# A gated cross-attention and expert block: another order of the lead-in

## The diff under test

The slots now begin at -4. What the slots -13 to -5 held is written out ahead of them, engine by engine. The second unit's tiles are projected into the four banks of the scores (`big`) and turned in the two banks of the outputs; the context's keys are projected right behind the first unit's tiles, into `tv` and `pj`, and normed in two halves; the first values go to `pj` and `tv` in turn; the copies for GpSimd's low parts lie in `p_lo` and no longer in `p`. The 8 maxima of unit 0 come in a row, with the context's values and the first values between them. The weights' low parts are made in 11 pieces, in the order of use. The normalisation of the second batch starts in slot -3 and its rows are turned in slot 1 (before: slots -7 and -3). The mask row is one copy per batch, broadcast in the matmul's operand.

```diff
-        FIRST, LAST = -13, SLOTS + 4
+        FIRST, LAST = -4, SLOTS + 4
...
-        qk_at = {8 * u - 20 + 2 * t: QT * u + t for u in range(1, UNITS) for t in range(QT)}
-        t_at = {8 * u - 18 + 2 * t: QT * u + t for u in range(1, UNITS) for t in range(QT)}
-        v_at = {16 * w - 13 + 4 * t: QT * w + t for w in range(UNITS // 2) for t in range(QT)}
+        qk_at = {8 * u - 20 + 2 * t: QT * u + t for u in range(2, UNITS) for t in range(QT)}
+        t_at = {8 * u - 18 + 2 * t: QT * u + t for u in range(2, UNITS) for t in range(QT)}
+        v_at = {16 * w - 13 + 4 * t: QT * w + t for w in range(1, UNITS // 2) for t in range(QT)}
         W_AT = {8 * u - 8 if u else FIRST: u for u in range(UNITS)}
-        KC_AT = {8 * u - 7: u for u in range(UNITS)}
-        VBD_AT = {8 * u - 4: u for u in range(UNITS)}
+        KC_AT = {8 * u - 7 if u else FIRST: u for u in range(UNITS)}
+        VBD_AT = {8 * u - 4 if u else -1: u for u in range(UNITS)}
         cs_at = {8 * u - 4: u for u in range(UNITS)}
-        CTX_AT = -13
-        LN1_AT = -7
+        LN1_AT = -3
         nm_at = {8 * u - 3: u for u in range(UNITS)}
         cst_at = {8 * u: u for u in range(UNITS)}
 
         def s_pair(n):
 
             j = n + 11
-            return j if 0 <= j < SLOTS else None
-        COPIED = (1,)
-        def lo_counts(k):
-            copied = sum(tau // QT in COPIED for tau in range(k))
-            return k - copied, copied
+            return j if 8 <= j < SLOTS else None
...
+            need(eng, lo_ok, min(k, QT) + max(k - 2 * QT, 0))
+            need(eng, lop_ok, min(k, 2 * QT) - QT)
...
+        def need_tv(eng, n):
+            need(eng, vf32_ok, QT)
+            need(eng, lo_ok, QT + len([m for m in t_at if m < n]))
+            need(eng, vlo_ok, len([m for m in v_at if m < n]))
+        W_PARTS = ([(0, 0, 2 * GC)] + [(g, GC, GC) for g in range(1, NG)] + [(1, 0, GC)]
+                   + [(g, 2 * GC, GC) for g in range(NG)] + [(g, 0, GC) for g in range(2, NG)])
+        W_ALL = len(W_PARTS)
...
-            return big[:, 512 * tau:512 * (tau + 1)] if tau < QT else o_ps[0][:, :] if tau in (QT + 1, QT + 3) else pj[:, :]
+            return big[:, 512 * (tau % QT):512 * (tau % QT + 1)] if tau < 2 * QT else pj[:, :]
 
         def turn_bank(tau):
-            return (tv, pj, o_ps[0], o_ps[1])[tau][:, :] if tau < QT else tv[:, :]
+            return (o_ps[tau % 2] if tau < 2 * QT else tv)[:, :]
+        def first_v_bank(t):
+            return (pj, tv)[t % 2][:, :]
+        def ctx_banks():
+            return tv, pj
...
-            def weights_lo(g):
+            def weights_lo(i):
+                g, first, width = W_PARTS[i]
                 pool.wait_ge(whi_ok, g + 1)
-                cols = slice(g * W3, (g + 1) * W3)
-                nc.gpsimd.tensor_tensor(wqkv_lo[:, cols], wqkv[:, cols], wqkv_hi[:, cols],
-                                        ALU.subtract).then_inc(wlo_ok, 1)
+                cols = slice(g * W3 + first, g * W3 + first + width)
+                nc.gpsimd.tensor_tensor(wqkv_lo[:, cols], wqkv[:, cols], wqkv_hi[:, cols], ALU.subtract).then_inc(wlo_ok, 1)
...
+            for k in range(2):
+                nc.gpsimd.memset(K1c[k][:, :], 0.0)
 
             pool.wait_ge(z_ok, 1 + QT)
             weights_lo(0)
+            for k in range(2):
+                nc.gpsimd.memset(Vbd[k][:, :, :], 0.0).then_inc(const_z, 1)
             pool.wait_ge(lnlo_ok, 2)
-            weights_lo(1)
-            for tau in range(QT):
+            for i in range(1, NG):
+                weights_lo(i)
+            inverse_rms(0)
+            inverse_rms(1)
+            weights_lo(NG)
+            inverse_rms(2)
+            inverse_rms(3)
+            pool.wait_ge(cms_ok, 1)
+            nc.gpsimd.tensor_tensor(kc_r[:, :], kc_ms[:, :], power[0:BC, :], ALU.pow).then_inc(crr_ok, 1)
+            for tau in range(QT, 2 * QT):
                 inverse_rms(tau)
-            weights_lo(2)
-            weights_lo(3)
-            for k in range(2):
-                nc.gpsimd.memset(K1c[k][:, :], 0.0)
-                nc.gpsimd.memset(Vbd[k][:, :, :], 0.0).then_inc(const_z, 1)
+            for i in range(NG + 1, W_ALL):
+                weights_lo(i)
             nc.gpsimd.memset(K2c[1][:, :], 0.0).then_inc(const_z, 1)
             for k in range(2):
                 last = nc.gpsimd.memset(V[k][:, :, :, DH:DH + 1], V_SCALE)
             last.then_inc(const_z, 1)
+            for t in range(QT):
+                toks = slice(t * P, (t + 1) * P)
+                pool.wait_ge(f32_ok, t + 1)
+                nc.gpsimd.tensor_tensor(HL[1][:, 1, :, toks], copies[t % 2].rearrange("p (c n) -> p c n", c=4),
+                                        HL[1][:, 0, :, toks], ALU.subtract).then_inc(lop_ok, 1)
+            for t in range(QT):
+                pool.wait_ge(vf32_ok, t + 1)
+                nc.gpsimd.tensor_tensor(V[0][:, t, :, DH + 1:VW], copies[2 + t % 2].rearrange("p (h d) -> p h d", d=DH),
+                                        V[0][:, t, :, 0:DH], ALU.subtract).then_inc(vlop_ok, 1)
...
+            def context_squares():
+                act.wait_ge(ck_mm, 1)
+                for k, bank in enumerate(ctx_banks()):
+                    nc.scalar.activation(sqc[0:BC, 512 * k:512 * (k + 1)], bank[0:BC, :], ACT.Square).then_inc(csq_ok, 1)
             for tau in range(QT):
                 squared(tau)
-            for tau in range(QT):
-                high_halves(tau)
+            context_squares()
+            high_halves(0)
+            high_halves(1)
+            squared(4)
+            squared(5)
+            high_halves(2)
+            high_halves(3)
+            squared(6)
+            squared(7)
             act.wait_ge(gates_in, 32)
             nc.scalar.activation(gates_t[:, :], gates[:, :], ACT.Tanh).then_inc(gate_ok, 1)
+            high_halves(4)
+            high_halves(5)
+            act.wait_ge(ckT_ok, 1)
+            nc.scalar.copy(kc_hl[:, 0, :, :], tv[:, :].rearrange("p (c n) -> p c n", n=BC)).then_inc(ckhi_ok, 1)
+            high_halves(6)
+            high_halves(7)
+            act.wait_ge(cv_mm, 1)
+            nc.scalar.activation(vc[:, :, 0:DH], st_ps[0:BC, :].rearrange("p (h d) -> p h d", d=DH), ACT.Copy,
+                                 scale=V_SCALE).then_inc(cvhi_ok, 1)
+            for t in range(QT):
+                act.wait_ge(v_mm, t + 1)
+                nc.scalar.activation(V[0][:, t, :, 0:DH], first_v_bank(t).rearrange("p (h d) -> p h d", d=DH), ACT.Copy,
+                                     scale=V_SCALE).then_inc(vhi_ok, 1)
+                need(act, vlop_ok, t - 1)
+                nc.scalar.activation(copies[2 + t % 2], first_v_bank(t), ACT.Copy, scale=V_SCALE).then_inc(vf32_ok, 1)
...
             normalise_qk(0)
             normalise_qk(1)
+            dve.wait_ge(csq_ok, 2)
+            nc.vector.tensor_reduce(kc_sq[:, :], sqc[0:BC, :].rearrange("p (h d) -> p h d", d=DH), AX_X,
+                                    ALU.add).then_inc(css_ok, 1)
+            dve.wait_ge(css_ok, 1)
+            nc.vector.tensor_scalar(kc_ms[:, :], kc_sq[:, :], 1.0 / DH, RMS_EPS ** 2, ALU.mult, ALU.max).then_inc(cms_ok, 1)
             low_halves(0)
             normalise_qk(2)
             low_halves(1)
+            mean_squares(4)
             normalise_qk(3)
+            mean_squares(5)
             low_halves(2)
             low_halves(3)
+            dve.wait_ge(crr_ok, 1)
+            for k, bank in enumerate(ctx_banks()):
+                nc.vector.tensor_tensor(kcn[0:BC, 512 * k:512 * (k + 1)].rearrange("p (h d) -> p h d", d=DH),
+                                        bank[0:BC, :].rearrange("p (h d) -> p h d", d=DH),
+                                        kc_r[:, 8 * k:8 * (k + 1)].unsqueeze(2).broadcast_to([BC, 8, DH]),
+                                        ALU.mult).then_inc(cnorm_ok, 1)
+            mean_squares(6)
+            mean_squares(7)
+            normalise_qk(4)
+            normalise_qk(5)
+            dve.wait_ge(ckhi_ok, 1)
+            nc.vector.tensor_tensor(kc_hl[:, 1, :, :], tv[:, :].rearrange("p (c n) -> p c n", n=BC),
+                                    kc_hl[:, 0, :, :], ALU.subtract).then_inc(cklo_ok, 1)
+            normalise_qk(6)
+            normalise_qk(7)
+            for j in range(8):
+                maximum(j)
+                if j == 2:
+                    dve.wait_ge(cvhi_ok, 1)
+                    nc.vector.scalar_tensor_tensor(out=vc[:, :, DH + 1:VW],
+                                                   in0=st_ps[0:BC, :].rearrange("p (h d) -> p h d", d=DH),
+                                                   scalar=V_SCALE, in1=vc[:, :, 0:DH], op0=ALU.mult,
+                                                   op1=ALU.subtract).then_inc(cvlo_ok, 1)
...
+            def first_values(t):
+                project(first_v_bank(t), slice(t * P, (t + 1) * P), (0, 2)).then_inc(v_mm, 1)
             pe.wait_ge(wlo_ok, 1)
             pe.wait_ge(lnlo_ok, 2)
```

(141 more changed lines are left out.)

29 lines of the change are left out of this document (removed).

## The program it belongs to

```python
def xattn(x, latents, mask):      # x: the context, 2 x 32 rows of 128; latents: 2 x 512 rows of 128
    xn, ln = layernorm(x), layernorm(latents)
    q = ln @ Wq                   # 16 heads of 64
    k, v = concat([xn @ Wkv, ln @ Wkv], axis=1)   # split into keys and values
    qn = rmsnorm(q, qn_g) * 64 ** -0.5
    kn = rmsnorm(k, kn_g)
    attn = softmax(where(mask, qn @ kn.T, -max))
    return (attn @ v) @ Wout + bout

x = x + tanh(g_xattn) * xattn(ctx, layernorm(x), mask)
x = x + tanh(g_ffn) * top2_experts(layernorm(x))         # 8 experts, 128 -> 256 -> 128, gated
```

## Baseline

| | before |
|---|---|
| time, median of 3 runs | 379.69 us (377.49 to 379.92) |
| the profiled execution's time | 380.09 us |
| its span | 378.3 us |
| granted TensorE clock, mean | 0.935 |
| TensorE busy | 319.7 us (85%) |
| VectorE busy | 289.8 us (77%) |
| GpSimd busy | 255.3 us (67%) |
| ScalarE busy | 194.4 us (51%) |

### One profiled run, no edit

One profiled execution on the slowest core, in us unless ns is written; L12 is line 12 of the kernel. 1 busy time (PEld: TensorE's weight loads), 2 busy tenths in 40 slices (PEclk: granted clock), 3 DMA queues, 4 the chain that ended last, 5 costly groups with the idle time before them and its releaser, 6 DMA issues.

```text
span 378.3 us, 9354 instructions
## 1 busy us (share of the span) xinstructions
PE 319.7 (85%) x3618; PEld 196.8 (52%) x3641; DVE 289.8 (77%) x578; ACT 194.4 (51%) x329; POOL 255.3 (67%) x197
## 2 busy tenths in 40 slices
PE   1644745879999999999999999999998798769993
PEld 0122422326556555555566555777876575535562
DVE  4874564778888889898898885874726988889994
ACT  2532326554565655565565645655682547235551
POOL 7694458478888888797898897746763426326652
PEclk9966576699999999999999999999999999989997
DMA  6307000350260440620701607543000000001001
GB/s 186 103 15 152 2 9 1 74 103 3 38 138 8 95 84 6 138 41 3 170 11 26 149 7 196 102 116 107 3 0 2 2 2 0 3 0 29 0 3 29
DMA packets 31470, 20.38 MB, mean 54 GB/s; under 512 B 11650, under 2 KB 30914, under 8 KB 31426
## 3 DMA queue, kind: packets, MB, share of 16 engines
q1 hardware_dynamic: 30482, 19.75, 23.0%
q10 hardware_dynamic: 944, 0.04, 0.2%
HBM read 5.87 MB, written 0.52 MB: 17 GB/s over the span
## 4 chain that ended last, share of the span: by engine, by line
POOL 29%; issue 27%; PE 24%; DVE 12%; ACT 5%; DMA 1%; POOLq 1%; DVEq 0%; ACTq 0%
POOL p_lo L519 15%; POOL p_lo L563 7%; POOL rms_r L442 3%; PE pj L1141 3%; PE tv L1177 2%; PE big L1248 2%; PE big L1249 2%; PE tv L1124 1%; PE o_ps L1164 1%; POOL pc_lo L525 1%; DVE sumsq L824 1%; PE o_ps L1165 1%; DVE qk L834 1%; PE o_ps L1170 1%; POOL v L537 1%
## 5 line engine op out<-in xcount | busy, mean ns | idle before, releaser
L519 POOL TENSOR_TENSOR p_lo<-p 128x1024 f16<-128x1024 f32 x64 | 120.6, 1900 | 21.0 <-ACT p L660 20.9
L660 ACT ACTIVATE p<-big 128x1024 f32<-128x1024 f32 x64 | 65.6, 1025 | 61.3 <-PE big L1249 59.2
L946 DVE TENSOR_REDUCE nm_main<-big 128x2 f32<-128x1024 f32 x64 | 78.2, 1222 | 16.7 <-PE big L1189 16.2
L442 POOL TENSOR_TENSOR rms_r<-meansq,power 128x8 f32<-128x8 f32 x32 | 52.3, 1638 | 29.2 <-DVE meansq L828 28.5
L563 POOL TENSOR_TENSOR p_lo<-p,p_lo 128x512 f16<-128x512 f32 x32 | 37.1, 1160 | 47.1 <-ACT p_lo L738 44.8
L1248 PE MATMUL big<-w 128*128 128x512 f16 x128 | 48.9, 382 | 1.4 <-ACT p L660 1.4
L1249 PE MATMUL big<-w 68*128 68x512 f16 x128 | 48.7, 380 | 0.0
L1164 PEld LDWEIGHTS o_ps<-v,p 128*128 128x128 bf16 x512 | 35.9, 99 | 9.4 <-issue 4.1
L1164 PE MATMUL o_ps<-v,p 128*128 128x65 f16 x512 | 40.7, 194 | 0.0
L1165 PE MATMUL o_ps<-v,p 128*128 128x64 f16 x512 | 40.6, 195 | 0.0
L1165 PEld LDWEIGHTS o_ps<-v,p 128*128 128x128 bf16 x512 | 34.4, 98 | 5.5 <-issue 0.3
(11 more groups left out here) (206 smaller groups left out, 778.2 us busy)
## 6 DMA issues: line engine op xcount, KB each, us to landing
w<-hl SPq DMA_DIRECT2D x64, 128.0 KB, 3.5
w<-hl SPq DMA_DIRECT2D x16, 256.0 KB, 4.1
hl<-n_kernel_gating_EDF_dram SPq DMA_DIRECT2D x1, 1024.0 KB, 6.3
hl<-L_ffn_kernel_up_EDF_dram SPq DMA_DIRECT2D x1, 1024.0 KB, 5.7
o_sb<-in_L_xattn_Wkv_dram SPq DMA_DIRECT2D x2, 384.0 KB, 7.1
x_sb<-in_x_dram SPq DMA_DIRECT2D x2, 256.0 KB, 4.4
wout<-in_L_xattn_Wout_dram SPq DMA_DIRECT2D x1, 512.0 KB, 5.0
k1c<-kc_hl SPq DMA_DIRECT2D x32, 8.0 KB, 1.8
```

The costliest lines, as they stand in the source:

```text
L442: nc.gpsimd.tensor_tensor(rms_r[:, tau % QT, :], meansq[:, tau % QT, :], power[:, 0:8], ALU.pow).then_inc(rr_ok, 1)
L519: nc.gpsimd.tensor_tensor(p_lo[m % NP][:, :], p[m % NP][:, :], p_hi[m % NP], ALU.subtract).then_inc(plo_ok, 1)
L660: nc.scalar.activation(p[n % NP][:, :], st_ps, ACT.Exp).then_inc(exp_ok, 1)
L946: nc.vector.tensor_reduce(nm_main[:, u % 2, 2 * c:2 * c + 2, q], s2_ps.rearrange("p (k n) -> p k n", k=2), AX_X, ALU.max, negate=True).the ...
```

## Forecast, written ahead of the run

The tile chain, no engine, was taken to bound the lead-in, and TensorE the rest; first exponential at 68 us, 9.3 earlier, less 1.3 given back, so 379.7 - 8.0 = 371.7 us, range 366 to 377.

## On the chip

New time over old: 0.9689, so faster.

The kernel after takes 366.53 us (median of 4 runs, 364.95 to 367.87) against 379.46 us (4 runs of the kernel before beside it): a ratio of 0.9689, 95% interval 0.9656 to 0.9723. The profiled execution took 366.17 us, its span is 364.4 us (before 378.3), and the mean granted clock is 0.964 (before 0.935).

The account below looks back on a forecast made before the run.

Parts of the forecast that it names:

- The lead-in is bound by no engine but by one tile's chain, 6.83 us for each: Before the first exponential (77.30 us): the second unit's tiles pass one at a time, 6.83 us apart, with no engine the limit.
- The first score starts near 41 us: Lead-in: two groups of four roots (6.44 us each), the context's root (2.90) and VectorE's 12 us precede the first score.
- Eight scores and maxima take 16 us, and the context values 2.5 more, until 59.5: Row of maxima after the first score: about 1.95 us each, eight make 16, context values show 2.5, ending at 59.5 us.
- Context scores, minimum, turn and copy take, with the second batch's normalisation, 8.5 us more: Between the maxima and the first exponential: these take 8.5 us, putting that exponential at 68 us, 9.3 earlier.
- The first slots give back 1.3 us: In the slots: the second batch's rows, turned and split there now, give back about 1.3 us of the lead.
- The in-order queues block each other and TensorE stays at its lower clock, 381 us: Strongest counter-case, lead-in and first slots: blocked queues, delayed slots and low clock win nothing, 381 us; within 1% had 0.15.

## Review

### Why the prediction was right, and in which step it missed

The kernel took 366.53 us where 371.7 was forecast and 379.46 was measured before. The main cause of the measured gain is that the second unit's four tiles (projection, squares, inverse root, scaling, turning) are in flight together in the four score banks. With this part alone undone (one tile projected, squared, rooted, scaled and turned before the next, all else as in the kernel after) the time was 382.3 us, 15.8 above the 366.5 of the kernel after, and above the 379.0 of the kernel before in the same comparison. Its inverse roots lay 6.5 us apart, with GpSimd idle for 3.75 to 4.9 us ahead of each; in the batch they come in pairs, 1.6 us apart. An estimated 2.4 of the 15.8 us are TensorE's lower clock in those tiles.

- "The lead-in is bound by no engine but by one tile's chain, 6.83 us for each": right. The serial form showed 6.5 us again in a kernel with other banks and other weight pieces. GpSimd was not far from being a limit all the same, busy for 8.1 of 10 us between 60 and 70. The forecast took one distance for all. The second unit's four roots of the kernel before start at 37.37, 43.88, 53.62 and 60.45 us, and the gap of 9.7 had another reason: turn and values shared a bank, and a turn waited behind the values' low part. The kernel before with another bank for the values alone took 374.1 us, 4.9 less.
- "The first score starts near 41 us": right in the number, it started at 39.8, but the terms named for it don't give 41. Two groups of roots and the context's, 2 x 6.44 + 2.90 us from 15.63 on, end at 31.4; with VectorE's 12 us behind them in full it would be 43.4, and how much of the 12 is hidden isn't said. Measured, the roots ended at 34.4 us, and the context's low part, two scalings and two turns took 5.4 more. So part of this hit is luck.
- "Eight scores and maxima take 16 us, and the context values 2.5 more, until 59.5": this is the step that missed. The row took 15.1 us from the first score (39.81) to the end of the last maximum (54.96), not 18.5. A score and its maximum recurred every 1.71 to 1.94 us, apart from two steps of 2.09 and 2.27 with the context's values in them, and the values' projections mostly ran under the maxima, half of them at the full clock (0.22 us for 512 columns). The forecast took 1.95 for each and let more of the values show.
- "Context scores, minimum, turn and copy take, with the second batch's normalisation, 8.5 us more": the sum was right, 63.16 - 54.96 = 8.2 us, but not all its terms. With GpSimd's part of the normalisation (3.9 us) moved away from there the time was 366.35 us, no difference shown. ScalarE's part (1.65 us) did hold the first exponential: its last score matmul had started at 62.20 us and takes about 0.2, which makes an estimated 0.7 us. What the forecast left out is the third unit's first tile, whose turn and projections stood in TensorE's queue ahead of the scores from 58.68 to 61.04 us.
- "The first slots give back 1.3 us": mis-sized, and made of other parts than the one named. The lead at the first exponential was 14.1 us, at the second 10.6, at the fourth 12.7, at the last 13.6, so 0.5 was lost in the end. The first figure holds 2.4 us that aren't the tiles' lead, as the kernel before waited there for GpSimd's low part of the values (2.11 us idle), and at the second exponential 1.1 are lost again: the root of the third unit's second tile lay 11.7 us earlier than before, but from its turn to the exponential it took 4.3 us at TensorE's low clock against 2.8 at its full one (0.4 came back, as the old turn had a wait for the values). Two of the 3.0 us that came back came between the third and the fourth exponential. There the kernel before ran at a granted 0.72 (82 to 88 us) and needed 5.3 us (82.39 to 87.71), where the kernel after needed 3.3 (71.76 to 75.05) at 1.0; 1.6 of the 2.0 are in the same TensorE work, from the turn to the scores. What gave the rest, and what the second batch's rows cost, was not tried.
- The sum of 371.7 us was thus too high by 3.4 us for the row, 1.2 for the first score, 0.8 for the slots and 0.3 for the last term. With these 5.7 the forecast gain of 8.0 becomes 13.7, and the spans differ by 13.9. The medians differ by 12.9. The time lies 0.5 us above the lower end of the range of 366 to 377.
- "The in-order queues block each other and TensorE stays at its lower clock, 381 us": did not come. The granted clock over the lead-in was 0.78 (17.0 to 63.2 us), before 0.69 (31.0 to 77.3 us). A trace of it was there, the 1.5 us of lower clock ahead of the second exponential. The clock is a small part of the gain as far as was tried: filler matmuls in the kernel before raised it to 0.84 and 0.94 there and won 2.4 us, their own time taken in.

The two clock levels are seen directly: the batch's first projections at 22.1 us start 0.21 us apart for 512 columns, which is 2.4 GHz, and the same matmuls at 59.6 us, after TensorE's idle time behind the maxima, 0.43 us apart, which is 1.2 GHz. The Trainium skill says in "TensorE: Matmul & The Clock Gate", section "What's actually happening", that the slow state is the default and that activity releases it. By that rule, the trace agrees: where filler matmuls were added to the kernel before, the granted clock rose from 0.69 to 0.89 over 31.0 to 77.3 us.

The whole is not the sum of its parts. Undoing the batch costs 15.8 us, more than the 12.9 won. One reason is that the row of maxima, once between the tiles, now costs some 6 us in the open (with seven of eight cut to 16 columns the time was 360.5 us); that they cost little in the old order is read from its trace and was not tried. The smaller weight pieces are worth about 2.0 (368.5 us with four, though the two intervals overlap a little). Another bank for the values was worth 4.9 in the old order. How much of it the new order would lose if turns and values shared a bank again was not tried. That the context's keys come early was not tried by itself either.

The Trainium skill advises, in "Perfetto Trace Analysis", section "Optimization Strategy", to find the gaps on the engine of interest and then what blocks there, and it notes that the same gap recurring on an engine that should be saturated can mean too little SBUF or PSUM for the next tile. In this case the recurring gap was on GpSimd, and banks alone did not close it: with the four banks in place and the tiles one at a time it was 3.75 to 4.9 us ahead of each root. With the banks and an order that uses them it is down to one of 1.75 us among these four roots.

### What to carry to other kernels

When no engine is busy throughout and the same group of short operations recurs at a fixed distance on all of them, the distance is the latency of one item's chain. Several items in flight shorten it, and that needs a bank for each and queues that work stage by stage. Work that was hidden between the items comes out into the open, so price it: here the batch was worth 15.8 us and the row of maxima took some 6 back.

Before moving an operation that a forecast names as a cost, look in the chain of waits for what stands ahead of the next stage. Here GpSimd's part of the normalisation was short, near and not on the path, and a tile's chain in TensorE's queue was. And take a lead at more than one place: at the first exponential it read 14.1 us, of which 2.4 came from another wait of the kernel before.

### What the runs showed of the hardware that was not expected

- Thirty-six idle-filling matmuls of 512 columns made the kernel before faster, not slower, by 2.4 us (ratio 0.9947, 0.9924 to 0.9970): the granted clock rose from 0.69 to 0.89 over 31 to 77.3 us, and they gave back more than they cost.
- The granted clock reads 1.00 over the first 20 us of the kernel before, and yet its first projections of 512 columns, from 12.94 to 17.20 us, follow each other 0.43 us apart, which is the 1.2 GHz level:

```profile
15.28 0.43 PE big L1100
15.70 0.43 PE big L1101
```

In such a stretch the distance between matmuls tells the clock, and the column does not.
